# The last layer of a four-layer graph network as one stage: row sums on TensorE, a shorter chain of row numbers, and an aggregation that begins on the first four tiles

## The edit

One function, last_layer, takes the place of the two stages. Statistics go by groups of eight tiles, with the rest of the normalisation of a group on GpSimd. The row sums of squares, and the product with the bias, come from TensorE, out of transposed squares and one-column matmuls. The chain of row numbers has fewer and fused instructions, the series of artanh runs beside the logarithms, and tables of ScalarE are loaded by hand ahead of their use. c1 is applied on ScalarE and the bias with c2 on VectorE, by four tiles; the first two blocks of the aggregation take turns by quarters, and block 0 waits for its tiles by fours. hyperbolic_in stays for another path of the program, which does not run on these inputs.

```diff
-    hyperbolic_in(nc, m, a, "fast")
-    aggregate_compact(nc, m, "l2", out)
+    last_layer(nc, m, a, out)
```

```diff
+def last_layer(nc, m, a, out):
...
+        t_bank, mx_bank, mt_bank, sum_bank = m.acc[0], m.acc[1], m.acc[3], m.acc[2][:, 0, :]
+        GROUPS, PER = T // GT, GT // BT
...
+        @block.gpsimd
...
+            for g in range(GROUPS):
...
+                pool.wait_ge(mv_ready, g + 1)
+                link(pool.tensor_scalar(var[:, at], mv[:, at, 1], LN_EPS, None, ALU.add))
+                link(pool.tensor_scalar(neg_mean[:, at], mv[:, at, 0], -1.0, None, ALU.mult))
+                pool.wait_ge(root_step, g * 2 + 2)
+                rsqrt_newton(pool, link, rstd[:, at], y0[:, at], var[:, at], tmp[:, at], 1.0)
+                link(pool.tensor_tensor(shift[:, at], neg_mean[:, at], rstd[:, at], ALU.mult))
...
+        @block.tensor
...
+            def square_sums(src, ib, first):
+                for t in range(BT):
+                    mm = pe.matmul(sum_bank[:, first + ib * BT + t:first + ib * BT + t + 1], src[:, ib % 2, t * P:(t + 1) * P],
+                                   m.ones[:, :], start=True, stop=True)
+                return mm
+
+            def products(ib):
...
+                pe.wait_ge(t_copied, ib + 1)
...
+                for t in range(BT):
+                    mm = pe.matmul(mx_bank[:, r, t * P:(t + 1) * P], blk_t[:, r, t * P:(t + 1) * P], w_t[:, :], start=True, stop=True)
+                mm.then_inc(mx_full, 1)
...
+                pe.matmul(mt_bank[:, r, :], w_t[:, :], blk_t[:, r, :], start=True, stop=True).then_inc(mt_full, 1)
+                for t in range(BT):
+                    at = 2 * T + ib * BT + t
+                    pe.matmul(sum_bank[:, at:at + 1], blk_t[:, r, t * P:(t + 1) * P], w_bias[:, :], start=True, stop=True)
+                pe.wait_ge(t_squared, ib + 1)
+                square_sums(sq_t, ib, 0).then_inc(sums_full, 1)
+
+            def product_sums(ib):
+                pe.wait_ge(mt_squared, ib + 1)
+                square_sums(mx_sq_t, ib, T).then_inc(sums_full, 1)
...
+            transposes(0)
+            for ib in range(NB):
+                if ib + 1 < NB:
+                    transposes(ib + 1)
+                products(ib)
+                if ib:
+                    product_sums(ib - 1)
+            product_sums(NB - 1)
+
+            def quarter(ib, par, k, slot):
...
+                for j in range(QT):
+                    t = k * QT + j
+                    if isinstance(ib, int) and ib == 0 and t % BT == 0:
+                        pe.wait_ge(halves_ready, t // BT + 1)
+                        pe.nop(nofuse=True)
+                    for it in range(BT):
+                        mm = pe.matmul(m.acc[2 * par + it // 2][:, it % 2, 0:HW],
+                                       bits[:, slot, j * W + it * P:j * W + (it + 1) * P],
+                                       m.hh[:, t, 0:HW], start=(t == 0), stop=(t == T - 1))
+                mm.then_inc(bits_used, 1)
+
+            for k in range(4):
+                for par in range(2):
+                    quarter(par, par, k, (2 * k + par) % 4)
...
+        @block.scalar
+        def _(act):
+            act.preload_act_table_set("natural_log_exp_and_others")
...
+            act.preload_act_table_set("exp_and_others")
+            act.wait_ge(for_act, 3)
+            give(act.activation(th[:, :], arg[:, :], ACT.Tanh), 5)
+            act.preload_act_table_set("natural_log_exp_and_others")
...
+            def part(ib):
+                for t in range(ib * BT, (ib + 1) * BT):
+                    last = act.activation(m.agg[:, t, :], mx[:, t, :], ACT.Copy, scale=s["c1"][:, t:t + 1])
+                last.then_inc(part_ready, 1)
+
+            def high(ib):
+                act.wait_ge(sum_ready, ib + 1)
+                act.activation(m.hh[:, rows(ib), 0:D], m.agg[:, rows(ib), :], ACT.Copy).then_inc(high_ready, 1)
+
+            act.wait_ge(c_ready, 1)
+            part(0)
+            for ib in range(NB):
+                if ib + 1 < NB:
+                    part(ib + 1)
+                high(ib)
...
+        @block.vector
...
+            def copy_t(ib):
...
+                dve.tensor_copy(blk_t[:, ib % 2, :], t_bank[:, ib % 2, :]).then_inc(t_copied, 1)
...
+            def artanh_series(n):
+                tt(S("sq"), n, n, ALU.mult)
+                ts(S("poly"), S("sq"), 1 / 15, ALU.mult)
+                for k in (13, 11, 9, 7, 5, 3):
+                    stt(S("poly"), S("poly"), 1 / k, S("sq"), ALU.add, ALU.mult)
+                stt(S("poly"), S("poly"), 1.0, n, ALU.add, ALU.mult)
...
+            def with_bias(ib):
+                dve.wait_ge(part_ready, ib + 1)
+                for t in range(ib * BT, (ib + 1) * BT):
+                    last = dve.scalar_tensor_tensor(out=m.agg[:, t, :], in0=bias[:, :], scalar=s["c2"][:, t:t + 1],
+                                                    in1=m.agg[:, t, :], op0=ALU.mult, op1=ALU.add)
+                last.then_inc(sum_ready, 1)
+
+            def low_half(ib):
+                dve.wait_ge(high_ready, ib + 1)
+                dve.tensor_tensor(m.hh[:, rows(ib), D:2 * D], m.agg[:, rows(ib), :], m.hh[:, rows(ib), 0:D],
+                                  ALU.subtract).then_inc(halves_ready, 1)
```

More of the change, by code:

```diff
@@ L1 @@
+import math
 from contextlib import ExitStack
@@ new lines, in last_layer, with used_after, blocks @@
+        rows = lambda ib: slice(ib * BT, (ib + 1) * BT)
+        t_bank, mx_bank, mt_bank, sum_bank = m.acc[0], m.acc[1], m.acc[3], m.acc[2][:, 0, :]
+        GROUPS, PER = T // GT, GT // BT
+        def used_after(ib):
+            return (11 if ib == 0 else 12) if isinstance(ib, int) else ib * 4 + 8
+        def blocks(eng, body):
+            body(0, 0)
+            body(1, 1)
+            with eng.Fori(0, NB // 2 - 1) as pair:
+                for par in range(2):
+                    body(pair * 2 + (2 + par), par)
@@ L623, in tail_on_vector @@
-            dve.tensor_tensor(rows, rows, relu[:, :, :], ALU.add).then_inc(x_ready, 1)
+            at = m.x[:, rows(ib), :] if isinstance(ib, int) else m.x[:, bass.ds(ib * BT, BT), :]
+            dve.tensor_tensor(at, at, relu[:, :, :], ALU.add).then_inc(x_ready, 1)
         @block.sync
         def _(sp):
-            with sp.Fori(0, NB) as ib:
-                for k in range(4):
[L629 to L632, removed]
+            sp.dma_start(w_t[:, :], a["L2_gnn_weight"]).then_inc(w_in, 16)
@@ new lines, in _, with load @@
+            sp.dma_start(bias[:, :], a["L2_gnn_bias"]).then_inc(w_in, 16)
+            def load(ib, k, slot, use):
+                sp.wait_ge(bits_used, use)
+                at = slice(k * KQ // 2, (k + 1) * KQ // 2)
+                src = m.adj8[ib][:, at] if isinstance(ib, int) else m.adj8[bass.ds(ib, 1), :, at].rearrange("b p n -> (b p) n")
+                sp.dma_start(bits[:, slot, :].bitcast(BF16), src).then_inc(bits_in[slot], 16)
+            for k in range(4):
+                for par in range(2):
+                    load(par, k, (2 * k + par) % 4, 2 * k + par + 1)
@@ new lines, in _, with link @@
+            with sp.Fori(0, NB - 2) as i:
+                for k in range(4):
+                    load(i + 2, k, k, i * 4 + (k + 9))
+        @block.gpsimd
+        def _(pool):
+            pool.memset(eps[:, :], LN_EPS).then_inc(made, 1)
+            pool.memset(exp_shift[:, :], EXP_SHIFT).then_inc(made, 1)
+            pool.memset(m.hh[:, :, 2 * D:HP], 1.0).then_inc(made, 1)
+            for g in range(GROUPS):
+                at = slice(g * GT, (g + 1) * GT)
+                count = [0]
+                def link(ins):
+                    count[0] += 1
+                    ins.then_inc(norm_step, 1)
+                    pool.wait_ge(norm_step, g * NORM_STEPS + count[0])
+                pool.wait_ge(mv_ready, g + 1)
[4 more added lines that the diff above has]
+                link(pool.tensor_tensor(shift[:, at], neg_mean[:, at], rstd[:, at], ALU.mult))
+                assert count[0] == NORM_STEPS
+                pool.sem_inc(shift_ready, 1)
+            pool.wait_ge(stored, NB * 16)
@@ L636, in _, with transposes @@
             pe.sem_inc(bits_used, 4)
-            with pe.Fori(0, NB // 2) as pair:
+            pe.wait_ge(w_in, 32)
+            def transposes(ib):
+                pe.wait_ge(h_ready, ib + 1)
+                if ib >= 2:
+                    pe.wait_ge(t_copied, ib - 1)
+                for t in range(BT):
+                    mm = pe.transpose(t_bank[:, ib % 2, t * P:(t + 1) * P], m.agg[:, ib * BT + t, :], m.ident[:, :])
+                mm.then_inc(t_full, 1)
+            def square_sums(src, ib, first):
[3 more added lines that the diff above has]
+                return mm
@@ new lines, in products @@
+            def products(ib):
+                r = ib % 2
+                pe.wait_ge(t_copied, ib + 1)
+                if ib >= 2:
+                    pe.wait_ge(mx_copied, ib - 1)
+                for t in range(BT):
```

(208 more changed lines are left out.)

87 lines of the change are left out of this document (55 added, 32 removed).

## The computation

```python
h = jnp.maximum(_layernorm(x, axis=-1), 0.0)
x = x + _L2_gnn_ref(h, adj, L2_gnn_weight, L2_gnn_bias)

def _L2_gnn_ref(x, adj, weight, bias):
    h = proj(mobius_matvec(weight, x, C_IN), C_IN)      # needs |x|, |x @ W.T|
    hyp_bias = proj(expmap0(bias[None, :], C_IN), C_IN)
    h = proj(mobius_add(h, hyp_bias, C_IN), C_IN)       # needs (x @ W.T) . bias
    x_tangent = logmap0(h, C_IN)
    support_t = adj @ x_tangent
    h = proj(expmap0(support_t, C_IN), C_IN)
    xt = jax.nn.relu(logmap0(h, C_IN))
    return proj(expmap0(xt, C_OUT), C_OUT)
```

## The kernel as it stood

| what | value |
|---|---|
| median of three executions | 1498.18 us (1491.38 to 1498.51) |
| the profiled execution | 1490.9 us, span 1489.3 us |
| busy over the span: TensorE, VectorE, ScalarE, GpSimd | 78%, 75%, 57%, 46% |
| last step of the mixer ends, first statistics of the last layer begin | 1168.6 us, 1168.9 us |
| last matmul of the aggregation ends | 1471.5 us |
| mean granted clock of TensorE | 0.92 |

### Profiler output for the unedited kernel

The page is one execution under the profiler, slowest core; times in us unless marked ns, Lnnn a source line. Parts: engine busy times, 40 slices in busy tenths (PEclk is TensorE's granted clock), DMA queues, the critical chain, the costliest instruction groups (busy, mean ns, idle before and its releaser), DMA issues. The chain is left out here.

```text
span 1489.3 us, 22217 instructions
## 1 busy us (share of the span) xinstructions
PE 1164.5 (78%) x5676; PEld 650.9 (44%) x5676; DVE 1114.1 (75%) x1839; ACT 849.6 (57%) x1364; POOL 688.7 (46%) x597
## 2 busy tenths in 40 slices
PE   2677677777597989998999899999887450299995
PEld 1445444444232434443444343444332340288884
DVE  6899999999206798988898889888999556522223
ACT  7888888888335556564656464646564251133333
POOL 3022112111208687878787878787989151200000
PEclk9798999999798999999999999999998775599998
DMA  8899999998326565655565656564555000255551
GB/s 300 330 386 387 385 385 381 386 388 339 115 80 209 175 193 179 190 173 182 171 196 168 183 170 204 163 208 144 170 151 171 4 0 0 89 149 168 166 164 42
DMA packets 110033, 299.52 MB, mean 201 GB/s; under 512 B 13240, under 2 KB 13888, under 8 KB 97152
## 3 DMA queue, kind: packets, MB, share of 16 engines
q1 hardware_dynamic: 93952, 269.33, 54.1%
q10 hardware_dynamic: 16016, 29.50, 5.2%
HBM read 269.29 MB, written 29.49 MB: 201 GB/s over the span
## 5 line engine op out<-in xcount | busy, mean ns | idle before, releaser
L933 POOL TENSOR_TENSOR bx_fast<-dtu_fast,bbc_fast 128x512 f32<-128x512 f32 x320 | 416.9, 1330 | 2.8 <-DMA bbc_fast<-bc_rows 1.3
L1119 DVE TENSOR_TENSOR_SCAN hs_fast<-ps,state_fast,bx_fast 128x512 f32<-128x512 f32 x320 | 399.6, 1269 | 11.1 <-issue 6.8
L1082 ACT ACTIVATE ps<-dts_fast,decay_fast 128x512 f32<-128x512 f32 x320 | 217.4, 688 | 220.3 <-DVE hs_fast L1119 218.8
L1291 PE MATMUL ps<-h_halves,ident 128*128 128x512 f32 x640 | 332.7, 609 | 5.0 <-DVE yg_fast L1135 5.0
L503 PE MATMUL ps<-h_halves,masked 128*128 128x257 f16 x1600 | 215.0, 292 | 103.9 <-DVE masked L376 71.0
L646 PE MATMUL ps<-h_halves,bits_l 128*128 128x257 f16 x1600 | 178.9, 275 | 67.3 <-DMA bits_l<-adj_compact 67.3
L503 PEld LDWEIGHTS ps<-h_halves,masked 128*128 128x128 fp8e4 x1600 | 158.9, 103 | 164.1 <-issue 135.8
L1221 PE MATMUL ps<-bits_fast,agg 128*128 128x512 fp8e4 x800 | 206.8, 382 | 15.7 <-DMA bits_fast<-adj_compact 15.6
L646 PEld LDWEIGHTS ps<-h_halves,bits_l 128*128 128x128 fp8e4 x1600 | 157.0, 98 | 89.1 <-issue 67.4
L299 ACT ACTIVATE sign_out<-adj 128x2048 bf16<-128x2048 uint32 x100 | 190.8, 1908 | 4.1 <-issue 1.6
L1127 DVE TENSOR_TENSOR h_halves<-hs_fast,ps 128x512 f32<-128x512 f32 x240 | 159.2, 664 | 33.0 <-PE ps L1280 32.4
(11 more groups left out here) (273 smaller groups left out, 1290.5 us busy)
## 6 DMA issues: line engine op xcount, KB each, us to landing
adj<-in_adj SPq DMA_DIRECT2D x100, 1024.0 KB, 7.8
bbc_fast<-bc_rows SPq DMA_DIRECT2D x320, 256.0 KB, 3.7
adj_compact<-bits ACTq DMA_DIRECT2D x100, 256.0 KB, 7.1
bits_fast<-adj_compact SPq DMA_DIRECT2D x80, 320.0 KB, 4.0
bits_l<-adj_compact SPq DMA_DIRECT2D x40, 640.0 KB, 3.9
cbc_fast<-bc_rows SPq DMA_DIRECT2D x80, 256.0 KB, 3.4
x_cur<-in_x SPq DMA_DIRECT2D x5, 512.0 KB, 9.1
h_block<-in_L_gnn_h SPq DMA_DIRECT2D x10, 256.0 KB, 7.9
```

The source lines that it names most:

```text
L933: pool.tensor_tensor(bx[:, u % RG, :], dtu[:, q, u // ST, :], bbc[:, u % 4, :], ALU.mult).then_inc(bx_ready, 1)
L1082: act.activation(da_bank[u % 3], dts[:, q, u // ST, :], ACT.Exp, scale=decay[:, u:u + 1]).then_inc(a_ready, 1)
L1119: dve.tensor_tensor_scan(hs[:, u % RG, :], da_bank[u % 3], bx[:, u % RG, :], state[:, u:u + 1], ALU.mult, ALU.add).then_inc(scan_done, 1)
L1291: pe.matmul(y_bank, m.ident[:, :], ps[:, u % RG, :], start=(n == 0), stop=(n == ST - 1)).then_inc(p_used, 1)
```

## Expected

The prediction took a chain of engine waits to bound the kernel up to the last aggregation, and TensorE the aggregation itself. Its terms, 14 - 9 - 12 - 24 = minus 31 us, led from 1498.2 to 1467 us, range 1450 to 1486.

## On the chip

Change in run time: -1.7%.

The changed kernel takes 1471.03 us (median of four, 1470.58 to 1471.90) against 1498.35 us before (median of four, 1491.38 to 1500.42). The ratio is 0.983, with a 95% interval of 0.980 to 0.987: 27 us less. The profiled execution took 1470.58 us, its span is 1465.9 us.

The account below looks back on a forecast made before the run.

Parts of the forecast that it names:

- The chain of row numbers: Stage after the ten blocks, 30.4 us before: 28 of 93 links and four table loads leave the path, minus 12 us.
- the part behind the first matmul: Aggregation and tail, to the end of the kernel: the tail was said to stay as it was.
- Earlier transposes: Start of the last layer: with statistics by groups of eight tiles, transposes begin near 1176 instead of 1184.78, minus 9 us.
- From the row numbers c1 and c2 to the first matmul of the aggregation: Stretch of 31.1 us before: first four tiles ready after about 5 us, short wait in the first quarter, minus 24 us.
- The ten blocks of products and row sums: Stage between transposes and chain, 46.3 us before: TensorE becomes the limit, clock mostly rises, 60 us, plus 14.
- The strongest way to the other side: Ten blocks with the clock staying at half: 106 us, kernel near 1513 us; slower had chance 0.04.

## Afterwards

### Why the prediction was right, and which of its steps missed

The prediction said 1467 us, from four terms; the kernel takes 1471.03 us, and three of the terms were close while one missed. The total was nearer than the steps: the term that missed was 8.0 us too low (22.0 for 14), and 4.7 us of that came back by luck, net, from errors of the other three and from the part behind the first matmul, which was put at no change. The main cause of the gain of 27 us is that the aggregation, which TensorE bounds, begins sooner after the start of the last layer: 97.8 us behind it in place of 123.7. That is 47.9 us taken out of three pieces, less 22.0 us that the row sums on TensorE put in; the remaining 1.8 us lie behind the aggregation's start.

- Earlier transposes through statistics by groups of eight tiles: 9 us predicted, 8.4 us measured (15.9 to 7.5 us from the first statistics).
- The chain of row numbers, 28 links (single small instructions) fewer and four table loads of ScalarE off the path: 12 us predicted, 12.8 us measured (30.4 to 17.6 us). VectorE's instructions went from 93 to 65. Counting links at 0.235 us and the loads at 1.28 us, both from the timeline, gives 11.7 us; the logarithms that now run beside the series were named and not priced. The Trainium skill, page "ScalarE activation tables: per-element evaluation and per-set limits", section "What a function is on this engine", puts two functions of different sets one table load of 1283 ns apart, and the traces agree with 1.28 us a load.
- From the row numbers c1 and c2 to the first matmul of the aggregation, which now begins on four tiles: 24 us predicted, 26.7 us measured (31.1 to 4.4 us). The prediction had four more tiles ready every 2.3 us and a short wait of TensorE in the first quarter; they came every 1.69 us, and the aggregation took 178.2 us, against 179.0 before, so no such wait shows. With a wait for all the halves put in front of the aggregation the first matmul came 14.5 us later, and with the adjacency loads made late as well another 4.0 us. The other 8.2 us are the forming itself, which no run took apart; before, VectorE's instructions with two inputs took 2.80 us beside GpSimd's and 1.23 us without them.
- The ten blocks of products and row sums (a block is four tiles of 128 rows): this is the step that missed. The prediction put them at 60 us, 14 more than before, since TensorE would be the limit and "the clock should mostly rise". They took 68.4 us, 22.0 more. TensorE was busy for 68.32 us of them, yet its mean granted clock was 0.70. The estimate of the work at full clock was too high rather than too low: 5.3 us a block predicted, 4.8 us in the one stretch at full clock. The error was to read from the rows before that a busy engine is given the full clock. There the busy stretches had wide matmuls; here stretches of one-column matmuls lie between the wide ones.

That the clock follows the kind of matmul was shown by one run: with the twelve one-column matmuls of a block replaced by three of 512 columns (the sums themselves are left out there, and constants stand in for them), about the same TensorE time at full clock (5.0 us a block against 4.8), the granted clock stayed at 1.00 once it had risen, the ten blocks took 52.7 us, and the kernel 1455.3 us. Which property of the one-column matmuls does it, the moving columns, the 24 weight loads or the 128 stationary columns, is open, as the run changed all three. At the full clock throughout, the ten blocks of the changed kernel would have taken some 48 us (ten at 4.82) and the kernel some 1451 us, an estimate. The Trainium skill, page "TensorE: Matmul & The Clock Gate", Part 1, says that the gate follows how busy the engine has been. By the profile's busy time, 68.32 of 68.40 us at a mean clock of 0.70, the trace does not agree, and the measurement decides.

The larger point is the row sums themselves, which the prediction counted as a cost without asking what it would be without them. With the sums put back on VectorE, ScalarE and GpSimd inside the new stage, the ten blocks took 36.7 us and the kernel 1440.8 us, 30.3 us faster than the change as a whole. So row sums on TensorE cost 31.7 us here: 15.7 us through the clock and 16.0 us (52.7 less 36.7) through work put on TensorE when it had become the limit, while VectorE stood idle for 50 of 68 us. The second part still holds some 2.6 us of low clock at the start of the stage (52.7 less ten blocks of 5.01). Before the change the same reductions had stood in 46.3 us, and they were not what set that time, as they took their 20.4 us in the 36.7 us too. The trace before puts it down to ScalarE, which handed rows over in groups of eight tiles: TensorE then sat idle for 4.2 to 4.6 us, three times, until the transposed block was copied. The faster kernel hands over by four tiles, but no run changed that alone.

The strongest way to the other side, a clock at half throughout the ten blocks with 106 us and 1513 us in all, happened in part: the mean clock of 0.70 is one that was low for more than half of the stage, but it rose again and again. Its price was too high as well: twice the 4.82 us of a block at full clock gives 96 us, and 1499 us in all (an estimate).

The mixer ahead of the changed code ended up to 10.5 us earlier or later from one profile to the next. Why is left open; no run looked at it, and it is the reason that pieces were compared from the start of the last layer.

### What to carry to other kernels

Before work moves to another engine, divide the stage's time by its steps and ask which engine will be the limit afterwards: here the reductions filled idle time of VectorE, and the same sums on TensorE cost 31.7 us. Where a stage that one engine bounds follows a chain, let it begin on the first piece, with its loads issued long ahead; that, a shorter chain (12.8 us) and earlier transposes (8.4 us) were the whole of this gain.

### What the runs showed of the hardware

- TensorE busy without a gap is no guarantee of the full clock. With 24 of 38 matmul instructions of a block one column wide, TensorE was busy for 68.32 of 68.40 us and had a mean clock of 0.70. The clock went between 1.2 and 2.4 GHz (0.53 to 1.00 in windows of 3 us), and it was the wide matmuls that fell mostly into the slow stretches: 1.91 us for a pair at 512 columns against 1.02 us at the full clock.
- A pair of fp32 matmuls with a single stationary column and 512 moving columns took as long (1.02 us, 0.86 us from one to the next) as a pair with 128 stationary columns, and with these in place of the one-column matmuls the clock stayed at 1.00.
- VectorE's instructions with two inputs took 2.80 and 2.91 us beside a GpSimd instruction with two inputs, 1.23 and 1.22 us alone. Its reductions with one input took 0.68 us, both in the kernel before and with the sums put back on VectorE, where GpSimd was busy for 19.51 of 22.80 us.
